# The first mixture of experts by routing: rows scattered to expert slots, 512-row blocks beside time mixing, results gathered back

### What does this kernel compute?

```python
# layer 0, time mixing (RWKV): x is normalized, mixed with its shifted self, projected
r, k, v = xr @ W_r.T, xk @ W_k.T, xv @ W_v.T
wkv = scan over 256 steps per batch            # running maximum and running sums
rwkv = sigmoid(r) * wkv
attn = batch_norm(rwkv) @ W_o.T
# layer 0, mixture of experts on the same normalized rows; D 128, H 512, E 8, top 2
logits = xt @ Wr + br
gate = softmax(logits where one of the two largest, else -inf)
h = relu(einsum('td,edh->teh', xt, W1) + b1)
y = einsum('teh,ehd->ted', h, W2) + b2
out = einsum('ted,te->td', y, gate)
# layer 1: x = x + attn + out, normalized again, W_in and silu, then a memory cell of 256
# steps, then attention and a second mixture of experts
```

### What was edited?

The experts no longer run densely. Each row's two experts are chosen ahead of time mixing; the positions of the rows in their experts' lists are counted by matmuls with a triangular matrix, each expert's list padded to whole blocks of 512 slots. Each half of the rows (8 units) has 23 blocks. GpSimd writes every normalized row twice into device memory by indirect DMA, 128 rows at a time. SyncE loads a block's rows and the weights of its expert (read from a register); TensorE transposes them, makes the hidden layer and the sums with 512 columns each, and transposes back; the block is stored. Later GpSimd gathers each row's two results by indirect DMA, and VectorE adds them scaled by the gate. The 46 blocks stand in the engines' programs beside the units of time mixing, four blocks to a pair of units. Loops of these stages are unrolled. W1 and W2 are no longer resident; a 512 KB tile of both is loaded for each block.

```diff
+GROUPS = 2
+GU = UNITS // GROUPS
+GT = GU * TILES
+QUADS = GT * 2 // 4 + E - 1
+SLOTS = QUADS * TOK
...
+            def load_weights(j):
+                if j % QUADS == 0:
+                    sp.wait_ge(sig["s_expert"], j // QUADS + 1)
+                if j >= 3:
+                    sp.wait_ge(sig["t_out"], j - 2)
+                e = sp.value_load(TILE_EXPERT[0:1, j:j + 1], min_val=0, max_val=E - 1)
+                sp.dma_start(WE[j % 3], A["WE"][bass.ds(e * P, P), :]).then_inc(weights_in[j % 3], 16)
+
+            def load_rows(j):
+                g, k = divmod(j, QUADS)
+                if j >= 2:
+                    sp.wait_ge(sig["t_tr"], j - 1)
+                if k == 0:
+                    for u in range(GU):
+                        sp.wait_ge(scattered[g * GU + u], 16 * 2 * TILES)
+                sp.dma_start(XI[j % 2], XS[g][k * TOK:(k + 1) * TOK, :].rearrange("(p i) d -> p (i d)", i=TILES))\
+                    .then_inc(rows_in[j % 2], 16)
...
+            def scatter(u):
+                for n in range(u * TILES, (u + 1) * TILES):
+                    for k in range(2):
+                        pool.indirect_dma_start(XS[u // GU][:, :], bass.IndirectOffsetOnAxis(ap=SLOT[:, k, n:n + 1], axis=0),
+                                                XN[:, n, :], None).then_inc(scattered[u], 16)
+
+            def gather(u):
+                if u == 0 or u == GU:
+                    last = (u // GU + 1) * QUADS - 1
+                    for k in range(2):
+                        pool.wait_ge(rows_out[k], 16 * ((last - k) // 2 + 1))
...
+                for i in range(TILES):
+                    for k in range(2):
+                        pool.indirect_dma_start(YG[u % 8][:, k, i, :], None, YS[u // GU][:, :],
+                                                bass.IndirectOffsetOnAxis(ap=SLOT[:, k, u * TILES + i:u * TILES + i + 1], axis=0))\
+                            .then_inc(gathered[u % 8], 16)
...
             pool.wait_ge(sig["g_ve"], 1)
...
+            for u in range(GU):
+                gather(u)
+            for u in range(GU - 1):
+                row_scale(u)
+            for u in range(GU, UNITS):
+                gather(u)
+                row_scale(u - 1)
+            row_scale(UNITS - 1)
             cell_pool(pool)
...
+            def hidden(j, c):
+                if c == 0:
+                    pe.wait_ge(weights_in[j % 3], 16 * (j // 3 + 1))
+                    pe.wait_ge(sig["t_xt"], j + 1)
+                if H0C * j + c >= 2:
+                    pe.wait_ge(sig["t_h"], H0C * j + c - 1)
+                mm(PB[4 + c % 2][:, :], WE[j % 3][:, c * P:(c + 1) * P], XTI, start=True,
+                   stop=True).then_inc(sig["t_hp"], 1)
...
+            def sums(j):
+                if j >= 1:
+                    pe.wait_ge(sig["t_yt"], j)
+                for c in range(H0C):
+                    pe.wait_ge(sig["t_h"], H0C * j + c + 1)
+                    last = mm(PB[6][:, :], WE[j % 3][:, TOK + c * P:TOK + (c + 1) * P], HID[:, c * TOK:(c + 1) * TOK],
+                              start=(c == 0), stop=(c == H0C - 1))
+                last.then_inc(sig["t_out"], 1)
...
+            transpose_tile(0)
+            for j in range(GROUPS * QUADS):
+                v, at = after_tile(j)
+                for c in range(2):
+                    hidden(j, c)
+                if j >= 1:
+                    transpose_back(j - 1)
+                for c in range(2, H0C):
+                    hidden(j, c)
+                if j + 1 < GROUPS * QUADS:
+                    transpose_tile(j + 1)
+                sums(j)
+                if v <= UNITS // 2 - 1 and at < 2:
+                    project(2 * v + at)
+                if j == 34:
+                    batch_mean()
+                if j == 35:
+                    batch_variance()
+                if j in UNIT_TILE:
+                    finish(UNIT_TILE[j])
+            transpose_back(GROUPS * QUADS - 1)
+            for u in range(GU, UNITS + 2):
+                finish(u)
             cell_pe(pe)
...
+            def add_rows(u):
+
+                tiles = slice(u * TILES, (u + 1) * TILES)
+                dve.wait_ge(sig["c_at"], u + 1)
+                V.tensor_tensor(X[:, tiles, :], X[:, tiles, :], PB[0][:, :].rearrange("p (n d) -> p n d", d=D),
+                                ALU.add).then_inc(sig["c_added"], 1)
+                dve.wait_ge(sig["c_added"], u + 1)
+                dve.wait_ge(gathered[u % 8], 16 * 2 * TILES * (u // 8 + 1))
...
+            for u in range(1, GU):
+                row_stats(u)
+                row_norm(u - 1)
+            row_norm(GU - 1)
+            for u in range(GU, UNITS):
+                row_stats(u)
+            dve.wait_ge(vec_loaded, 16 * 3)
+            choose(0)
+            place(0)
+            assign(0)
+            for u in range(GU, UNITS):
+                row_norm(u)
+            mix()
+            choose(1)
+            place(1)
+            assign(1)
+            for n in range(2):
+                running_maximum(n)
+            for stage in (running_sum, exponents):
+                for n in range(2):
+                    stage(n)
+            for v in range(UNITS // 2):
+                receptance(2 * v)
+                receptance(2 * v + 1)
+                if v + 1 < UNITS // 2:
+                    for stage in (running_maximum, running_sum, exponents):
+                        for k in range(2):
+                            stage(2 * v + 2 + k)
+            batch_weights()
```

More of the change, by code:

```diff
@@ L45 @@
 C_END = C_BACK + 4 * (HD + 1)
+GROUPS = 2
[3 more added lines that the diff above has]
+SLOTS = QUADS * TOK
+S_TRI = 0
+S_ONES = S_TRI + P
+S_REV = S_ONES + P
+S_FULL = S_REV + E
+S_QUAD = S_FULL + E
+S_B2 = S_QUAD + QUADS
+S_IOTA = S_B2 + E
+S_KEEP = S_IOTA + E
+S_END = S_KEEP + GT * E
 PER_LOOP = {"attend": 91, "experts": 105}
@@ new lines, in build @@
+        WD = cols(SC, 3584)
+        STAT = SC[:, 5632:6144]
+        MVR = STAT[:, 0:64].rearrange("p (b k) -> p b k", k=2)
+        BNR = STAT[:, 64:76].rearrange("p (b k) -> p b k", k=6)
+        MVU = STAT[:, 76:80].rearrange("p (b k) -> p b k", k=2)
+        GMS = STAT[:, 80:272].rearrange("p (k b) -> p k b", k=6)
+        GK = STAT[:, 272:400].rearrange("p (k n) -> p k n", k=2)
+        BIAS2 = STAT[:, 400:446]
+        MV2 = STAT[:, 446:462].rearrange("p (k i m) -> p k i m", k=2, m=2)
+        VE2, RSTD2 = (STAT[:, c:c + 8].rearrange("p (k i) -> p k i", k=2) for c in (462, 470))
@@ new lines, in build @@
+        ZEROS = W2f[:, 0:SLOTS * D // (4 * P)]
+        WE = [W2f[:, 1024 * k:1024 * k + 1024] for k in range(3)]
+        XI = [W2f[:, 3072 + TOK * k:3072 + TOK * (k + 1)] for k in range(2)]
+        XTI = XNT[:, :, :].rearrange("p n d -> p (n d)")
+        HID = W1[:, 2048:4096]
+        YTI = TB[:, :]
+        YI = (SC[:, 4096:4608], HTf[:, 3584:4096])
+        YG = [ap.rearrange("p (k i d) -> p k i d", k=2, d=D) for ap in (
+            SC[:, 4608:5632], QMf[:, 0:1024], QMf[:, 1024:2048], HTf[:, 0:1024], HTf[:, 1024:2048], HTf[:, 2048:3072],
+            W1[:, 0:1024], W1[:, 1024:2048])]
@@ L230, in norm_apply @@
[L230 to L247, removed]
@@ new lines, in _ @@
+            sp.dma_start(QMf[:, 0:S_END], A["CS"]).then_inc(vec_loaded, 16)
+            sp.dma_start(VEC[:, :], A["VEC"]).then_inc(vec_loaded, 16)
+            sp.dma_start(WA[:, :, :], A["WA"]).then_inc(vec_loaded, 16)
+            sp.dma_start(X[:, GT:, :], xs[:, GT:, :]).then_inc(x_loaded[2], 16)
+            sp.wait_ge(sig["zeros_set"], 1)
+            for g in range(GROUPS):
+                z = XS[g].rearrange("(c p r) d -> c p (r d)", c=4, p=P)
+                for c in range(4):
+                    sp.dma_start(z[c], ZEROS).then_inc(zero_filled, 16)
@@ L1276, in _ @@
+            sp.wait_ge(zero_filled, 16 * 4 * GROUPS)
+            for j in range(2):
+                load_weights(j)
+            for j in range(2):
+                load_rows(j)
+            for j in range(GROUPS * QUADS):
+                if j + 2 < GROUPS * QUADS:
+                    load_weights(j + 2)
+                    load_rows(j + 2)
+                if j >= 1:
+                    store_rows(j - 1)
+            store_rows(GROUPS * QUADS - 1)
             cell_sync(sp)
@@ L1280, in _ @@
         def _(pool):
[L1281 to L1284, removed]
-                    rstd_pow(RSTD2[:, k, :], VE2[:, k, :], TILES, sig["a_rstd"])
-            pool.wait_ge(sig["g_ve"], 1)
-            nc.gpsimd.tensor_tensor(GMS[:, 4, :], GMS[:, 3, :], NSC[:, 1, :], ALU.pow).then_inc(sig["g_rstd"], 1)
-            with pool.Fori(0, UNITS) as u:
-                pool.wait_ge(sig["c_var"], u + 1)
-                rstd_pow(RSTD[:, :], VE[:, :], TILES, sig["c_rstd"])
+            G = nc.gpsimd
@@ new lines, in row_scale @@
+            def row_scale(u):
+                pool.wait_ge(sig["c_var"], u + 1)
+                G.tensor_tensor(RSTD2[:, u % 2, :], VE2[:, u % 2, :], CST[:, C_NHALF:C_NHALF + TILES],
```

(265 more changed lines are left out.)

632 lines of the change are left out of this document (277 added, 355 removed).

### What did one profiled run look like?

The page is one execution under the profiler, slowest core; times in us unless marked ns, Lnnn a source line. Parts: engine busy times, 40 slices in busy tenths (PEclk is TensorE's granted clock), DMA queues, the critical chain, the costliest instruction groups (busy, mean ns, idle before and its releaser), DMA issues. The chain is left out here.

```text
span 3949.9 us, 71032 instructions
## 1 busy us (share of the span) xinstructions
PE 3207.6 (81%) x25924; PEld 2366.8 (60%) x25924; DVE 2855.7 (72%) x5504; ACT 1832.6 (46%) x3106; POOL 1801.8 (46%) x1189
## 2 busy tenths in 40 slices
PE   3432999999999978988989989887767777777678
PEld 1111777777777756766766766665555555555555
DVE  8997222222222279999999999988988888888884
ACT  2121344444444456656666666654444444444431
POOL 0000000000000057777777777767777777676661
PEclk7665999999999989999999999989889988888886
DMA  2000000000000000000000000000000000000001
GB/s 78 0 0 21 1 0 0 0 0 0 0 0 0 0 1 1 2 2 2 2 2 2 2 2 2 12 12 1 1 1 0 0 0 0 0 0 0 0 1 43
DMA packets 13613, 19.21 MB, mean 5 GB/s; under 512 B 920, under 2 KB 10816, under 8 KB 12864
## 3 DMA queue, kind: packets, MB, share of 16 engines
q1 hardware_dynamic: 13376, 16.06, 1.3%
HBM read 11.87 MB, written 4.19 MB: 4 GB/s over the span
## 5 line engine op out<-in xcount | busy, mean ns | idle before, releaser
L421 POOL TENSOR_TENSOR SC<-SC,HT 128x512 f32<-128x512 f32 x512 | 624.7, 1236 | 638.5 <-DVE SC L1096 638.5
L495 ACT ACTIVATE SC<-SC 128x512 f32<-128x512 f32 x512 | 318.3, 622 | 866.3 <-DVE SC L1088 866.3
L828 PE MATMUL PB<-SC,CST 128*128 128x128 f32 x4096 | 556.2, 293 | 165.9 <-POOL SC L427 150.9
L828 PEld LDWEIGHTS PB<-SC,CST 128*128 128x128 f32 x4096 | 513.2, 203 | 278.2 <-POOL SC L427 223.2
L427 POOL TENSOR_TENSOR SC<-SC,HT 128x1024 f32<-128x1024 f32 x256 | 601.4, 2349 | 4.1 <-DVE SC L1096 4.1
L1646 DVE SCALAR_TENSOR_TENSOR X<-PB,GATE,X 128x128 f32 (+1 forms) x512 | 144.2, 344 | 628.3 <-PE PB L1437 628.3
L1331 ACT ACTIVATE HT<-PS,CST 128x512 f32<-128x512 f32 x512 | 346.7, 688 | 499.4 <-PE PS L1402 497.7
L1437 PEld LDWEIGHTS PB<-W,HT 128*128 128x128 f32 x4096 | 478.9, 194 | 40.5 <-issue 38.2
L847 PE MATMUL PB<-W 128*128 128x128 f32 x2048 | 326.5, 325 | 214.5 <-ACT W L495 205.3
L1437 PE MATMUL PB<-W,HT 128*128 128x128 f32 x4096 | 483.7, 278 | 0.0
L238 POOL TENSOR_TENSOR RSTD<-VE,CST 128x4 f32<-128x4 f32 x16 | 16.1, 1007 | 997.0 <-DVE VE L228 997.0
(11 more groups left out here) (282 smaller groups left out, 4643.2 us busy)
## 6 DMA issues: line engine op xcount, KB each, us to landing
W<-in_W SPq DMA_DIRECT2D x2, 2048.0 KB
out<-X SPq DMA_DIRECT2D x16, 256.0 KB, 2.3
QM<-in_W1b SPq DMA_DIRECT2D x1, 1024.0 KB, 4.8
W<-in_W2b SPq DMA_DIRECT2D x1, 1024.0 KB, 4.7
X<-in_x SPq DMA_DIRECT2D x1, 512.0 KB, 4.4
WC<-in_WC SPq DMA_DIRECT2D x1, 264.0 KB
WA<-in_WA SPq DMA_DIRECT2D x1, 256.0 KB, 2.4
CST<-in_CST SPq DMA_DIRECT2D x1, 253.0 KB, 2.5
```

The costliest lines, as they stand in the source:

```text
L421: G.tensor_tensor(v3(rows(BS, h)), v3(rows(St, h)), half_bj(BT[:, st, :], h), ALU.mult).then_inc(sig["bs_ready"], 1)
L495: return nc.scalar.activation(dst, src, fn, **kw)
L828: last = mm(SUMS.rearrange("p (i l) -> p i l", l=4), ident, pq[:, :, 4 * m:4 * m + 4], start=(m == 0), stop=(m == NS // 4 - 1))
```

### How long did it take before?

| what | before |
|---|---|
| time, median of 3 | 3953.7 us |
| profiled execution, its time | 3951.73 us |
| its span | 3949.9 us |
| TensorE busy | 3207.6 us (81%) |
| VectorE busy | 2855.7 us (72%) |
| ScalarE busy | 1832.6 us (46%) |
| GpSimd busy | 1801.8 us (46%) |
| mean granted TensorE clock | 0.915 |
| bytes moved by DMA | 19.21 MB |

### What was predicted before the run?

The prediction took TensorE and VectorE to bound the kernel up to 1388 us, before an untouched memory cell. Its terms summed to about 855 us until the cell, 533 us less, giving 3420 us, range 3300 to 3550 us.

### What happened to the run time?

Run time went down by 14.8%.

The kernel after took 3369.0 us (median of 4 runs, 3367.4 to 3370.6) against 3953.1 us for the kernel before in the same comparison: a ratio of 0.852, 95% interval 0.8502 to 0.8538. That is 584 us less. The profiled execution has a span of 3366.1 us against 3949.9 us.

What follows compares the result with a forecast made beforehand.

Steps and rivals of the forecast that it cites:

- routing of the first half, then its 64 scatters: Before the first block: norms and routing on VectorE alone, 65 us, then 64 row scatters on the path, 90 us.
- seven pairs of units with four blocks each: Time mixing: per pair 37 us of blocks, some 8 us of projections, and ScalarE exchanges, 48 us; together 336 us.
- the last 18 blocks, and the first finishing half: After the pairs: 18 blocks at 9.3 us, 167 us, then 75 us more of waiting and work in finishing.
- gathers of the second half, and the drain: Just ahead of the cell: gathers that can't start before the last block, 90 us, and 30 us to drain.
- The cell untouched: Memory cell behind the experts: unchanged, so only its start counts, at about 855 us instead of 1388 us.
- The scatters on the path at about 1.4 us each: Row scatters before the blocks: no block starts without them; 1.4 us each, bounded by a GpSimd instruction and a store.
- The slower outcome: Indirect transfers: 192 of 256 on the path at 4.5 us each add 595 us, about 4015 us; chance of slower 0.05.
- the price of 9.3 us for a block: Expert block on TensorE beside time mixing: 9.3 us, at granted clock 0.67 with 512-column matmuls up to 847 ns.
- The wait behind the gathers of GpSimd's queue: First finishing half: its row scales stand behind all 64 gathers in GpSimd's queue, within 75 us of waiting and work.
- 7.0 us for a block and 6.8 us for an old unit-expert at the high clock: TensorE expert work: block of 8 matmuls at 596 ns and 8 transposes at 278 ns; old unit 4 and 16.

### Why was the prediction right?

The main cause of the 584 us is the smaller amount of expert work: 46 blocks of 7.75 us of TensorE (357 us) in place of 128 unit-experts of 7.0 us (896 us), on a stage in which TensorE was busy for 1004 of 1012 us before. With the same 46 blocks, but all of them behind time mixing, the kernel took 3529.6 us, 423 us below the kernel before; running them beside time mixing gives the other 161 us. With the blocks behind time mixing, the stage from the first expert matmul to the cell's first matmul took 586 us instead of 1011 us, and it began only 9 us earlier than in the kernel before, so it is this stage that gave the 423 us, and not the rest of the rewritten code. The expert work in it fell by 539 us and the stage by 425 us; the other 114 us go to the gathers and to waits in finishing the units. That the work was the larger part is also seen from the other side: the old kernel with three of its eight experts left, nothing routed and nothing hidden, took 3502.7 us, 450 us less. That run has waits of its own (4.1 us at a unit's start, and slow matmuls behind it), so 450 us is no exact price of the work.

The prediction said 3420 us, 3300 to 3550 us, from a sum up to the cell of about 855 us. Measured was 3369 us, and the cell started at 808 us. The terms, one by one:

| step of the sum | predicted us | measured us |
|---|---|---|
| routing of the first half, then its 64 scatters | 65 + 90 | 144 (52, then 88 of scatters, then the first rows land) |
| seven pairs of units with four blocks each | 336 | 293 |
| the last 18 blocks, and the first finishing half | 167 + 75 | 263 |
| gathers of the second half, and the drain | 90 + 30 | 108 |

Of the 45 us by which the sum was too long, 43 us are the pairs; the other three differences (11 and 12 us too long, 21 us too short) nearly cancel.

- The cell untouched, and so the time it may begin as the only thing that counts: right. Its length moved by 4 us, its start by 588 us.
- The scatters on the path at about 1.4 us each, from bounds of 1.04 and 2.3 us: right in size. 64 of them went out in 88.4 us, 1.38 us each counted from start to start; the gathers took 1.26 us each. The two bounds were a small GpSimd instruction and a store, neither of them such a transfer, so that 1.4 us came this close is in part luck. The slower outcome, at 4.5 us each, is far from both numbers. Of the 192 transfers that were counted on the path, the 64 gathers of the first half lay there only through the order of GpSimd's queue: with the row scales moved forward between them, the 56 us of idle TensorE fell to 5.75 us.
- Seven pairs at 48 us, made of 37 us of blocks, 8 us of projections and the rest for exchanges with ScalarE: mis-sized. A pair took 41.3 us: 31.0 us of blocks, 10.3 us of projections (24 records of 512 columns at 0.43 us), and no wait. The step that failed is the price of 9.3 us for a block, which carried over the slow projections that stood beside time mixing in the kernel before, at a granted clock of 0.67 (their 847 ns is the mean of one row, not its upper end). Once the blocks filled the gaps TensorE had no gaps left, the granted clock was 0.99, nearly all at the 2.4 GHz level, and a block took 7.75 us. The lower clock went with the waiting: with the blocks moved behind time mixing, the granted clock beside it was 0.69 again.
- The last blocks and the first finishing half at 242 us: 263 us, near in sum because two errors offset each other. The 18 blocks were priced at the slow 9.3 us though they don't stand beside time mixing; at 7.75 us they are 140 us of it instead of 167, and finishing with its waits cost 123 us instead of 75. The wait behind the gathers of GpSimd's queue was there as forecast (56 us of TensorE); putting each scale right behind the next unit's gathers took the kernel to 3324.4 us. The last six blocks with finishing between them took 18.1 us each (90.5 us for five, from 589.8 to 680.3 us); in each TensorE waits 5.74 us for VectorE, which first adds a whole unit's rows and only then normalizes the unit before. That wait was not in the sum one by one, and no run changed this order.
- 7.0 us for a block and 6.8 us for an old unit-expert at the high clock: near the measured 7.75 and 7.0 us, but by luck. The trace has two records for each 512-column matmul of the code (1024 for 512), and two for each 128-column one (4096 for 2048); the sum counted one of each. On the other side it took the mean duration for the time that an instruction occupies TensorE, 596 ns, where eight in a row take 3.44 us from first start to next group's start, 430 ns each, and 278 ns for a transpose, where four take 0.43 us. The errors nearly cancel: the eight matmuls of a block came to 4.8 us where they take 6.9, its eight transposes to 2.2 us where they take 0.9. The Trainium skill, "TensorE: Matmul & The Clock Gate", section "Step-by-step: what each phase is for", says that the drain of one matmul overlaps the fill of the next, so that a stream's cost is its gap and not its latency. The trace agrees: 430 ns of gap against 596 ns of recorded mean.

### What carries over to other kernels?

Cost an operation by the distance between starts in a stretch where it runs back to back, not by the mean duration of its row, and count the records against the code. Don't take a slow TensorE price from a stage whose idle time the change itself will fill: here the same engine went from a granted clock of 0.67 to 0.99. And on an engine that both issues transfers and does small work others wait for, the order of its queue is part of the path: two lines exchanged were worth 44.6 us here.

### What did the hardware show that was not expected?

Scatters were not of one length. With VectorE at rest or in operations with one input a scatter held GpSimd for 0.95 to 1.08 us, but some of those beside time mixing for up to 2.63 us. GpSimd and then VectorE of the kernel after, in order of time:

```profile
114.84 1.56 POOL L1341 DMA_INDIRECT slots_in<-RX,SLOT  x1 [0.30 <-issue]
116.71 2.63 POOL L1341 DMA_INDIRECT slots_in<-RX,SLOT  x1 [0.31 <-issue]
119.64 2.15 POOL L1341 DMA_INDIRECT slots_in<-RX,SLOT  x1 [0.30 <-issue]
122.10 0.96 POOL L1341 DMA_INDIRECT slots_in<-RX,SLOT  x1 [0.30 <-issue]
```

```profile
117.35 1.22 DVE L1842 TENSOR_TENSOR_SCAN RAW<-QM,SC 128x512 f32<-128x512 f32 x1
118.49 0.67 DVE L1843 TENSOR_TENSOR SC<-QM,SC 128x512 f32<-128x512 f32 x1
119.07 0.69 DVE L1845 TENSOR_TENSOR SC<-QM,RAW 128x512 f32<-128x512 f32 x1
119.67 0.69 DVE L1847 SCALAR_TENSOR_TENSOR SC<-SC 128x512 f32<-128x512 f32 x1
120.27 0.69 DVE L1849 TENSOR_TENSOR SC<-SC 128x512 f32<-128x512 f32 x1
120.88 3.35 DVE L1851 RECIPROCAL SC<-SC 128x512 f32<-128x512 f32 x1
```

The long scatters stand beside VectorE operations with two inputs in SBUF, and the length falls back to 0.96 us at 122.10 us, while the reciprocal, with one input, runs. The Trainium skill, "SBUF — State Buffer", section "Who interferes with whom", says that such an operation contends with a GpSimd instruction that reads SBUF. The trace fits it in part only: every scatter of 1.1 us and more stands beside such an operation, but those at 103.07 and 112.12 us stand wholly beside such operations and last 0.96 us too. The cause is not shown; no run here took the two apart. In all it is small: 128 scatters were busy for 139.8 us, 17 us more than 128 at 0.96 us.
